# A second order of operations in level 1, and unread products in level 3 of a four-level model

## The chip, the cores and the metric

The kernel runs on the eight NeuronCores of one Trainium2 chip. Each core computes one batch item of 256 tokens by 128 features and shares nothing with the others but the weights in HBM. All eight run the same instructions. The metric is the device time in microseconds of the slowest core. Before the change it is 576.65 us in the median of three runs.

## What is computed

The model has four levels. Each adds to the stream x an attention-like branch and a feed-forward branch of the normalized stream:

```
for level in range(4):
    xn = layernorm(x)
    x  = x + attn[level](xn) + ffn[level](xn)
```

Level 0 is a gated scan beside a mixture of experts. Level 1 is a chunked delta rule beside a stack of two layers with local attention (8 heads of 64, window 64) and a gated MLP. Level 2 is a small causal attention beside a stack of six such layers (16 heads). Level 3 is an attention with relative positions (16 heads of 8) beside eight experts, of which the two best are weighed per token:

```
AC    = einsum('bhld,bhmd->bhlm', q + u_bias, k)
BD    = einsum('bhld,hrd->bhlr',  q + v_bias, r)
score = (AC + rel_shift(BD)) / sqrt(DEPTH)
out   = einsum('bhlm,bhmd->bhld', softmax(score), v)
```

One layer of the stack in level 1, which is the other place of the change:

```
q, k, v = split(shift(x) @ wqkv);  q = l2norm(q) * qs;  k = l2norm(k) * ks
q, k = rotary(q, k)
x = x + local_attention(q, k, v) @ wo
h = layernorm(shift(x)) ;  a, g = split(h @ w1 + b1)
x = x + (a * gelu(g)) @ w2 + b2
```

## The kernel before

The program is written by hand: each engine has its own list of instructions, in order, and waits on semaphores that the others raise. TensorE (PE in the rows) multiplies into PSUM, which has eight banks. ScalarE (ACT), VectorE (DVE) and GpSimd (POOL) work on what comes out, and SyncE (SP) issues the DMAs. An engine never passes an instruction that waits. The stream lies with features on partitions and tokens along the free axis.

**Level 1.** `local_stack` walks 2 layers x 2 tiles of 128 tokens = 4 units of attention (s = 0 to 3), and for each the MLP, which runs one period later. A period is a walk through the nine ticks of the table ONE_UNIT. In a tick, each engine has a list of tasks: `q:a` is the task q of this period's unit, `out:p` the task out of the period before, `turn_out:pa` the same for a task of attention. There are five periods of nine ticks, 45 in all. The tasks of attention are the projections q, k, v; their squares and norms; the rotation (rotate_q, rotate_k on VectorE, add_q, add_k on GpSimd, L1091); the scale of the unit vectors (unit_scale on ScalarE, refine on VectorE, L279 to L1179); unit_q and unit_k (L1100); their transposes turn_q and turn_k (L790) with the copies keep_q and keep_k; scores (L822, L829); less_top, the scores less their largest (L1188, L1193); the transposes of these, probs and probs2 (L790), with exps on ScalarE (L1013), all through one PSUM bank; weigh (L851); normal; turn_out; out (L867). The tasks of the MLP are after_attention (L1211), centre (L875), var (L882), norm (L1217 to L1227, writing hn), gate and up (L890, L898), gelu, hidden (L1234), down (L907) and after_mlp (L1241). ScalarE loads a table ahead of gelu and another ahead of the exponentials (1.28 us each).

The query projection of period s + 1 waits for the MLP of period s - 1, which runs in period s.

`delta_rule` runs beside the stack: 25 steps, each a group of small products (L1371, L1383, L1502) in bank 7 that another engine must copy out before the next group. `interleave` issues its steps after the ticks 4 to 28, one each, by the function pace.

**Unread products.** `busy(core, pe, at, count)` (L87) issues bf16 products of 128 x 256 whose result nobody reads, into a bank that is free at that time. The dictionary UNREAD puts them in front of some tasks of levels 1 and 2, as ("out", 0): 18, which is in front of the output projection of the first tile. Level 3 has none before.

**Level 3.** TensorE first makes two layernorms in a row (centre L302, mean of squares L305), with two products for the positions after each (L2320). Then it runs `relative_attention` in periods n = -5 to 14, two halves each; after every second half one step of the experts comes in (L2081 gate and up, L2096 down). `products(n, u, c)` issues, in half c, the scores of unit n (L2367) and the relative products of unit n + 4 (L2354, 32 rows of the array). The projections of queries and keys (L2337) come at the ends of the first periods. ScalarE and VectorE copy the relative products out of two banks in turn, and the product behind waits for that copy.

## Time and profile before

| | us |
|---|---|
| median of three runs | 576.65 |
| the three runs | 576.39, 576.65, 584.97 |
| the profiled execution: its time | 577.28 |
| its span on the slowest core (core 4) | 575.5 |
| spans of the eight cores | 572.8, 569.7, 566.2, 561.5, 575.5, 561.0, 571.3, 558.5 |
| level 1 on core 4, first centring product to level 2's | 48.49 to 163.98 |
| level 3 on core 4 | 476.22 to 575.5 |

On core 4, TensorE is busy 490.4 us (85%) of the span, VectorE 382.4 (66%), ScalarE 314.0 (55%), GpSimd 175.3 (30%). The mean granted clock of TensorE is 0.918 there, where 1 is 2.4 GHz and 0.5 is 1.2 GHz.

How to read it: a row of a timeline gives the start in us from the span's start, the duration, engine, line, operation, output and inputs, and how many instructions are merged; an f32 product is two instructions in the profile. In brackets stands how long the engine sat idle before, and what it waited for. L12 is line 12 of the kernel.

### The profile page before, as it was taken

How to read it: one execution, taken by the hardware profiler on the slowest of the kernel's cores; microseconds unless marked ns; L12 is line 12 of the kernel's file. 1: busy time of each engine (PE TensorE's matmuls, PEld its weight loads, DVE VectorE, ACT ScalarE, POOL GpSimd, SP SyncE). 2: the span in 40 equal slices, each digit the busy share in tenths (PEclk: the TensorE clock that was granted, in tenths of full speed). 3: DMA queues.
4: the chain of work that ended last, by engine and by line, in shares of the span. 5: the costliest groups of instructions: out<-in, count | busy, mean ns of one | idle time of the engine just before them, and what ended most of it. 6: DMA issues, size and time to landing. Idle time of an engine off the chain costs nothing. (4 is left out here: it accounts for less than half of the span.)

```text
span 575.5 us, 14890 instructions; the slowest of 8 cores (558.5 to 575.5 us)
## 1 busy us (share of the span) xinstructions
PE 490.4 (85%) x5904; PEld 334.0 (58%) x5904; DVE 382.4 (66%) x891; ACT 314.0 (55%) x668; POOL 175.3 (30%) x165
## 2 busy tenths in 40 slices
PE   5996578797766699999999999999999767898986
PEld 3994356565632366766666566565565553555664
DVE  4856667766357377788787876867767525627873
ACT  3643324564535286766766768778777533423442
POOL 1620333202006061441623614416245101602330
PEclk9999669997969899999999999999999866658999
DMA  8942720000021610170161133025001006268800
GB/s 220 246 167 60 185 67 21 10 1 19 2 79 28 188 40 8 25 229 9 29 202 36 30 134 104 21 64 183 12 21 36 5 1 176 98 183 242 252 0 11
DMA packets 29269, 49.60 MB, mean 86 GB/s; under 512 B 4752, under 2 KB 22032, under 8 KB 28304
## 3 DMA queue, kind: packets, MB, share of 16 engines
q1 hardware_dynamic: 28928, 48.52, 29.3%
q8 instruction: 47, 0.77, 0.6%
q14 instruction: 22, 0.18, 0.1%
q10 hardware_dynamic: 272, 0.13, 0.1%
HBM read 35.82 MB, written 6.42 MB: 73 GB/s over the span
## 5 line engine op out<-in xcount | busy, mean ns | idle before, releaser
L1091 POOL TENSOR_TENSOR s_cs<-s_cs,s_sn 128x512 f32<-128x512 f32 x56 | 70.6, 1270 | 187.2 <-DVE s_sn L1161 187.2
L1100 POOL TENSOR_TENSOR s_qn<-s_cs,s_rn 128x512 f32<-128x512 f32 x52 | 54.2, 1052 | 34.8 <-DVE s_rn L1179 34.7
L987 ACT ACTIVATE s_sq<-psum 128x512 f32<-128x512 f32 x56 | 33.4, 597 | 47.7 <-PE psum L801 47.3
L801 PE MATMUL psum<-l_wqkv,s_ya 128*128 128x512 f32 x84 | 48.6, 678 | 10.6 <-issue 3.8
L1157 DVE TENSOR_TENSOR s_cs<-psum,s_tab 128x512 f32<-128x512 f32 x56 | 38.4, 686 | 18.4 <-ACT s_sq L987 18.3
L790 PE MATMUL psum<-pack_first,s_qn 128*128 128x128 f32 x224 | 37.4, 292 | 8.6 <-DVE s_qn L1100 5.4
L801 PE MATMUL psum<-s_wqkv,s_ya 128*128 128x512 f32 x84 | 43.2, 613 | 1.0 <-DVE s_sn L1161 0.7
L1043 ACT ACTIVATE s_va<-psum 64x256 f32<-64x256 f32 x96 | 36.3, 378 | 9.6 <-PE psum L801 8.4
L1077 ACT ACT_TABLE_LOAD x32 | 41.1, 1283 | 0.6
L1172 DVE TENSOR_REDUCE s_ss<-s_sq 128x8 f32<-128x512 f32 x56 | 36.9, 680 | 3.7 <-ACT s_sq L987 3.1
L1161 DVE TENSOR_TENSOR s_sn<-psum,s_tab 128x512 f32<-128x512 f32 x56 | 38.1, 680 | 0.0
L790 PEld LDWEIGHTS psum<-pack_first,s_qn 128*128 128x128 f32 x224 | 25.6, 146 | 15.2 <-DVE s_qn L1100 5.1
L2035 POOL TENSOR_TENSOR s_expert_weights_low<-s_expert_weights,s_expert_weights_high 128x512 fp32r<-128x512 f32 (+1 forms) x16 | 24.0, 1516 | 32.3 <-ACT s_expert_weights_high L2029 19.8
L867 PEld LDWEIGHTS psum<-s_oT,s_wo 128*128 128x128 f32 x224 | 28.9, 202 | 8.4 <-issue 8.4
L867 PE MATMUL psum<-s_oT,s_wo 128*128 128x128 f32 x224 | 29.5, 286 | 1.6 <-ACT s_oT L1054 1.6
L851 PEld LDWEIGHTS psum<-s_vb,s_prT 64*32 64x32 f32 (+1 forms) x832 | 21.0, 109 | 16.3 <-issue 11.6
L801 PEld LDWEIGHTS psum<-l_wqkv,s_ya 128*128 128x128 f32 x84 | 14.4, 206 | 27.0 <-DVE s_sn L1161 15.3
L2557 POOL TENSOR_TENSOR s_sp<-s_sp,s_mx 128x1024 f32<-128x1024 f32 x8 | 15.1, 1894 | 46.3 <-DVE s_mx L2581 46.3
L2081 PE MATMUL psum<-s_expert_x_low,s_expert_weights_high 128*128 128x256 f32 x84 | 28.7, 342 | 0.4 <-DVE s_expert_hid L2182 0.4
L790 PE MATMUL psum<-pack_first,s_sp 128*128 128x128 f32 x128 | 21.3, 291 | 7.6 <-DVE s_sp L1193 5.7
L829 PE MATMUL psum<-s_kT,s_qT 64*32 64x64 f32 (+1 forms) x1664 | 26.8, 234 | 1.1 <-ACT s_kT L1028 1.1
L2096 PE MATMUL psum<-s_expert_wd,s_expert_hid 128*128 128x128 f32 x168 | 26.8, 287 | 0.5 <-DVE s_expert_hid L2182 0.5
(407 smaller groups left out, 1177.8 us busy)
## 6 DMA issues: line engine op xcount, KB each, us to landing
rel_d<-s_raw SPq DMA_DIRECT2D x8, 768.0 KB, 4.5
s_vb<-s_va SPq DMA_DIRECT2D x72, 65.0 KB, 2.0
l_wqkv<-in_l_wqkv SPq DMA_DIRECT2D x3, 1536.0 KB, 9.2
s_wqkv<-in_l_wqkv SPq DMA_DIRECT2D x3, 1536.0 KB, 10.4
s_rel<-rel_d SPq DMA_DIRECT2D x8, 512.0 KB, 5.7
s_w<-in_l_w SPq DMA_DIRECT2D x8, 384.0 KB, 9.0
s_wo<-in_l_wo SPq DMA_DIRECT2D x6, 512.0 KB, 9.3
s_expert_weights<-in_l_wg SPq DMA_DIRECT2D x8, 192.0 KB, 6.2
```

What stands on the lines that cost most here:

```text
L790: mm = pe.transpose(psum[:, TURN, cols(j, P)], src(j), ident[:, :])
L801: pe.matmul(wide_bank(kind, u), ya[:, tile(s)], wqkv[(s // 2) % 2][:, cols(i * U + g, BANK)], start=True, stop=True).then_inc(sem(done), 1)
L867: mm = pe.matmul(narrow_product, wo[:, (s // 2) % 2, i, :], oT[:, s % 2, i, :], start=(i == 0), stop=(i == 4 * U - 1), skip_group_check=True)
L987: act.activation(sq[:, kind, :], wide_bank(("q", "k")[kind], u), ACT.Square).then_inc(sem(("q_squared", "k_squared")[kind]), 1)
L1043: last = act.activation(va[DH * e:DH * e + DH, r, :].rearrange("p (c j d) -> p c j d", c=2, j=4)[:, c, :, 0:DH], src[DH * c:DH * c + DH, : ...
L1077: return lambda s: act.preload_act_table_set(name)
L1091: engine.tensor_tensor(cs[:, kind, u % 3, :], cs[:, kind, u % 3, :], sn[:, kind, u % 2, :], ALU.add).then_inc(sem(("q_sum", "k_sum")[kind] ...
L1100: engine.tensor_tensor(qn[:, kind, u % 2, :].rearrange("p (h d) -> p h d", h=8), cs[:, kind, u % 3, :].rearrange("p (h d) -> p h d", h=8), ...
L1157: dve.tensor_tensor(cs[:, kind, u % 3, :].rearrange("p (h d) -> p h d", h=8), x, over(tab[:, layer % 2, t, 2 * kind, :], [0, 8], [1, DH]), ...
L1161: dve.tensor_tensor(y.rearrange("p h (f d) -> p h f d", f=2), swapped, over(tab[:, layer % 2, t, 2 * kind + 1, :], [0, 8], [hd, 2], [1, hd ...
L1172: dve.tensor_reduce(at, sq[:, kind, :].rearrange("p (h d) -> p h d", h=8), AX.X, ALU.add).then_inc(summed, 1)
L2081: mm = pe.matmul(at, part[:, j, i, cols(ic, P)], x[:, :], start=(n == 0), stop=(n == len(terms) - 1), skip_group_check=True)
```

## The change

Three edits. First, the table ONE_UNIT gets another order on each engine, with the same tasks. The first two ticks of before and after, of nine:

```diff
-    {"tensor": "q:a k:a turn_out:pa",
+    {"tensor": "q:a",
      "scalar": "square_q:a square_k:a keep_out:pa",
-     "vector": "normal:pa rotate_q:a norms_k:a",
+     "vector": "normal:pa rotate_q:a norms_q:a norms_k:a rotate_k:a",
+     "gpsimd": "add_q:a"},
+    {"tensor": "k:a turn_out:pa out:p",
+     "scalar": "unit_scale:a",
+     "vector": "after_attention:p",
      "gpsimd": ""},
```

In the ticks after these, centre comes alone with refine and add_k; then var, v and turn_k with unit_q and norm; then turn_q and scores; then gate with less_top on VectorE, and on ScalarE the table load, gelu and the second table load in a row; then up and probs; down and probs2; weigh. Second, the numbers of the delta rule's pace change. Third, level 3 gets unread products at four places:

```diff
-            "pace": paced(4, 1, 39, 1.45), "done": (sem("kept"), len(steps))}
+            "pace": paced(4, 1, 42, 1.55), "done": (sem("kept"), len(steps))}
...
+UNREAD_IN_3 = {('norm', 0): 5, (-4, 1): 14, (-3, 0): 5, (0, 1): 9}
...
         def products(n, u, c):
             s_on, r_on = 0 <= n < N, 0 <= u < N
+            if n < 3:
+                busy(core, pe, psum[:, WEIGHED, :], UNREAD_IN_3.get((n, c), 0))
             if s_on:
                 scores_free(n, c)
...
                 for i, norm in enumerate(norms):
-                    for _ in norm["tensor"](pe):
-                        pass
+                    free = core.psum[:, 6 - i, :]
+                    for part, _ in enumerate(norm["tensor"](pe)):
+                        if part == 0:
+                            busy(core, pe, free, UNREAD_IN_3.get(("norm", i), 0))
                     for j in range(2):
                         attention["positions"](pe, 2 * i + j)
 
+                    busy(core, pe, free, UNREAD_IN_3.get(("normed", i), 0))
                     pe.wait_ge(*norm["done"])
```

The keys are a period and a half of it, so (-4, 1) is the second half of period -4. ("norm", 0) is between the two products of the first layernorm. The key ("normed", i) is not in the dictionary, so nothing is issued there.

TensorE in period -4 of level 3, before. L2081 is the last product of the experts' step, L2354 (s_rS, s_qv) the relative products, L2337 a projection:

```order
L2081 MATMUL psum<-s_expert_x_high,s_expert_weights_high 128x256
L2354 MATMUL psum<-s_rS,s_qv 128x384 x2
L2337 MATMUL psum<-stream_h,s_wq 128x256 x2
L2354 MATMUL psum<-s_rS,s_qv 128x384 x2
```

And after, where the lines of level 3 are numbered three higher:

```order
L2081 MATMUL psum<-s_expert_x_high,s_expert_weights_high 128x256
L87 MATMUL psum<-pack_first 128x256 x14
L2357 MATMUL psum<-s_rS,s_qv 128x384 x2
L2340 MATMUL psum<-stream_h,s_wq 128x256 x2
L87 MATMUL psum<-pack_first 128x256 x5
L2357 MATMUL psum<-s_rS,s_qv 128x384 x2
```

Fourteen unread products stand in front of the second pair of relative products, and five in front of the pair of the next period.

VectorE in the third period of level 1, before, from refine's last operation on (L1179); s_hn is the MLP's normed stream, s_mx and s_sp are less_top, s_delta the delta rule's copies:

```order
L1179 SCALAR_TENSOR_TENSOR s_rn<-s_rn_step,s_rn 128x16
L1211 TENSOR_TENSOR s_ym<-s_ya,psum 64x128 x2
L1100 TENSOR_TENSOR s_qn<-s_cs,s_rn 128x512
L1616 COPY s_delta_UW<-psum 128x512
L1712 COPY s_delta_oT<-psum 128x64
L1715 COPY s_delta_S<-psum 128x128
L1707 TENSOR_TENSOR s_delta_vn<-s_delta_UW,psum 64x128
L1217 SCALAR_TENSOR_TENSOR s_rough<-psum,s_cols,s_rstd 128x128
L1220 SCALAR_TENSOR_TENSOR psum<-psum,pack_first,s_inverse 128x128
L1224 SCALAR_TENSOR_TENSOR s_hn<-psum,s_rough 128x128
L1227 TENSOR_SCALAR s_hn<-s_hn,s_cols 128x128
L1188 TENSOR_REDUCE s_mx<-psum 128x8
```

And after:

```order
L1179 SCALAR_TENSOR_TENSOR s_rn<-s_rn_step,s_rn 128x16
L1616 COPY s_delta_UW<-psum 128x512
L1100 TENSOR_TENSOR s_qn<-s_cs,s_rn 128x512
L1217 SCALAR_TENSOR_TENSOR s_rough<-psum,s_cols,s_rstd 128x128
L1220 SCALAR_TENSOR_TENSOR psum<-psum,pack_first,s_inverse 128x128
L1224 SCALAR_TENSOR_TENSOR s_hn<-psum,s_rough 128x128
L1227 TENSOR_SCALAR s_hn<-s_hn,s_cols 128x128
L1712 COPY s_delta_oT<-psum 128x64
L1715 COPY s_delta_S<-psum 128x128
L1707 TENSOR_TENSOR s_delta_vn<-s_delta_UW,psum 64x128
L1188 TENSOR_REDUCE s_mx<-psum 128x8
L1193 TENSOR_TENSOR s_sp<-psum,s_mx 128x1024
```

The addition of the stream (s_ym) no longer follows refine (it stands ahead of it now), the copy of s_delta_UW goes ahead of unit_q (s_qn), and the four operations on hn ahead of the delta rule's state; the subtraction s_delta_vn still stands directly in front of the scores' tops.

TensorE later in the same period, before, from the gate products on; the rows of 64 by 128 and the like are the delta rule's:

```order
L890 MATMUL psum<-s_hn,s_w 128x128 x3
L898 MATMUL psum<-s_hn,s_w 128x128 x3
L790 MATMUL psum<-pack_first,s_sp 128x128 x4
L1383 MATMUL psum<-s_delta_S,s_delta_UW 64x128
L790 MATMUL psum<-pack_first,s_sp 128x128 x4
L907 MATMUL psum<-s_hid,s_w 128x128 x3
```

And after:

```order
L890 MATMUL psum<-s_hn,s_w 128x128 x3
L1501 MATMUL psum<-s_delta_rkd,s_delta_S 128x64
L1502 MATMUL psum<-s_delta_intraT,s_delta_vn 128x64
L1383 MATMUL psum<-s_delta_vn,s_delta_written_t 128x128
L898 MATMUL psum<-s_hn,s_w 128x128 x3
L790 MATMUL psum<-pack_first,s_sp 128x128 x4
L1383 MATMUL psum<-s_delta_S,s_delta_UW 64x128
L907 MATMUL psum<-s_hid,s_w 128x128 x3
L790 MATMUL psum<-pack_first,s_sp 128x128 x4
```

The delta rule's next step comes between gate and up, and the down products (L907) stand ahead of the second turning of the probabilities (L790, s_sp).

## Rows read from the trace of the kernel before

**Rows 1.** Spans view: us from first to last instruction, mean granted TensorE clock

```profile
core 4: 575.5 us, clock 0.918
...
core 7: 558.5 us, clock 0.951
```

**Rows 2.** Windows, core 4: stretch, length, busy us PE PEld DVE ACT POOL, clock, DMA

```profile
495.00:521.00 26.00, 26.00 (x81) 15.17 (x80) 9.72 (x23) 6.16 (x13) 3.86 (x4) 0.50 0.52 158
```

**Rows 3.** Windows, core 7, level 3

```profile
484.00:493.00 9.00, 7.87 (x24) 4.67 (x26) 5.44 (x17) 2.65 (x6) 5.64 (x5) 0.50 0.21 87
494.00:558.00 64.00, 54.51 (x478) 37.92 (x476) 42.55 (x84) 25.94 (x54) 15.14 (x8) 0.98 0.51 155
```

**Rows 4.** Timeline of TensorE, core 4: start, us, instruction, [idle before <-releaser]

```profile
476.22 1.19 PE L302 MATMUL psum<-stream_x,pack_first 128*128 128x256 f32 x2 [2.85 <-PEq L128]
477.89 1.22 PE L305 MATMUL psum<-s_raw,pack_first 128*128 128x256 f32 x2 [0.47 <-ACT s_raw L310]
...
490.33 0.91 PE L2354 MATMUL psum<-s_rS,s_qv 32*128 32x384 f32 x4 [0.79 <-DVE s_qv L2565]
...
491.87 0.28 PE L2081 MATMUL psum<-s_expert_x_high,s_expert_weights_high 128*128 128x256 f32 x1
493.50 0.98 PE L2354 MATMUL psum<-s_rS,s_qv 32*128 32x384 f32 x4 [1.34 <-ACT s_raw L2501]
494.41 2.05 PE L2337 MATMUL psum<-stream_h,s_wq 128*128 128x256 f32 x4
...
502.28 2.08 PE L2337 MATMUL psum<-stream_h,s_wk 128*128 128x256 f32 x4
...
509.88 2.08 PE L2337 MATMUL psum<-stream_h,s_wk 128*128 128x256 f32 x4
```

**Rows 5.** Timeline of TensorE, core 7, level 3

```profile
467.53 1.19 PE L302 MATMUL psum<-stream_x,pack_first 128*128 128x256 f32 x2 [2.85 <-PEq L128]
...
485.13 1.72 PE L2354 MATMUL psum<-s_rS,s_qv 32*128 32x384 f32 x4 [2.19 <-ACT s_raw L2501]
...
494.17 1.13 PE L2337 MATMUL psum<-stream_h,s_wk 128*128 128x256 f32 x4
...
498.27 1.13 PE L2337 MATMUL psum<-stream_h,s_wk 128*128 128x256 f32 x4
...
507.52 0.48 PE L2367 MATMUL psum<-s_kS,s_qu 32*128 32x256 f32 x1 [1.05 <-DVE s_sp L2576]
```

**Rows 6.** Timeline of core 4: unread products at full, then at half clock

```profile
89.06 2.13 PE L87 MATMUL psum<-pack_first 128*128 128x256 bf16 x18
...
166.66 2.34 PE L87 MATMUL psum<-pack_first 128*128 128x256 bf16 x10
```

**Rows 7.** Timeline of core 4, third period of level 1, TensorE and VectorE

```profile
105.99 1.98 PE L801 MATMUL psum<-s_wqkv,s_ya 128*128 128x512 f32 x4
...
111.62 1.27 DVE L281 SCALAR_TENSOR_TENSOR s_rn_step<-s_ss,s_rn_step 128x16 f32<-128x16 f32 x1
...
116.93 0.43 PE L1383 MATMUL psum<-s_delta_S,s_delta_UW 128*64 128x128 f32 x2
...
117.40 0.29 DVE L1707 TENSOR_TENSOR s_delta_vn<-s_delta_UW,psum 64x128 f32<-64x128 f32 x1 [0.53 <-PE psum L1383]
...
117.83 1.10 PE L829 MATMUL psum<-s_kT,s_qT 64*64 64x128 f32 x32
...
119.53 1.22 DVE L1188 TENSOR_REDUCE s_mx<-psum 128x8 f32<-128x1024 f32 x1
...
124.17 0.83 PE L907 MATMUL psum<-s_hid,s_w 128*128 128x128 f32 x6
...
127.10 1.98 PE L801 MATMUL psum<-s_wqkv,s_ya 128*128 128x512 f32 x4
```

**Rows 8.** Timeline of core 4, fourth period of level 1

```profile
140.38 1.99 PE L829 MATMUL psum<-s_kT,s_qT 64*64 64x128 f32 x32
...
144.90 1.28 ACT L1013 ACT_TABLE_LOAD   x1
```

More of the change, by code:

```diff
@@ L550 @@
 ONE_UNIT = (
-    {"tensor": "q:a k:a turn_out:pa",
+    {"tensor": "q:a",
      "scalar": "square_q:a square_k:a keep_out:pa",
-     "vector": "normal:pa rotate_q:a norms_k:a",
-     "gpsimd": ""},
-    {"tensor": "",
-     "scalar": "unit_scale:a",
-     "vector": "norms_q:a",
-     "gpsimd": "add_q:a add_k:a"},
-    {"tensor": "v:a out:p",
-     "scalar": "keep_v:a",
-     "vector": "rotate_k:a refine:a after_attention:p unit_q:a",
-     "gpsimd": "unit_k:a"},
-    {"tensor": "centre:p turn_q:a var:p",
+     "vector": "normal:pa rotate_q:a norms_q:a norms_k:a rotate_k:a",
[3 more added lines that the diff above has]
+     "vector": "after_attention:p",
+     "gpsimd": ""},
+    {"tensor": "centre:p",
+     "scalar": "",
+     "vector": "refine:a",
+     "gpsimd": "add_k:a"},
+    {"tensor": "var:p v:a turn_k:a",
+     "scalar": "norm_square:p norm_scale:p",
+     "vector": "unit_q:a norm:p",
+     "gpsimd": "unit_k:a"},
+    {"tensor": "turn_q:a scores:a",
+     "scalar": "keep_k:a keep_v:a keep_q:a",
+     "vector": "",
+     "gpsimd": ""},
+    {"tensor": "gate:p",
+     "scalar": "gelu_set:p gelu:p exp_set:p",
+     "vector": "less_top:a",
+     "gpsimd": ""},
+    {"tensor": "up:p probs:a",
+     "scalar": "exps:a exps2:a",
+     "vector": "hidden:p",
+     "gpsimd": ""},
+    {"tensor": "down:p probs2:a",
+     "scalar": "",
+     "vector": "after_mlp:p",
+     "gpsimd": ""},
+    {"tensor": "weigh:a",
      "scalar": "",
      "vector": "",
-     "gpsimd": ""},
-    {"tensor": "turn_k:a",
-     "scalar": "norm_square:p keep_q:a keep_k:a",
-     "vector": "",
-     "gpsimd": ""},
-    {"tensor": "scores:a",
-     "scalar": "",
-     "vector": "norm:p less_top:a hidden:p",
-     "gpsimd": ""},
-    {"tensor": "gate:p up:p probs:a",
-     "scalar": "norm_scale:p gelu_set:p gelu:p",
-     "vector": "",
-     "gpsimd": ""},
-    {"tensor": "probs2:a down:p",
-     "scalar": "exps:a exps2:a",
-     "vector": "",
-     "gpsimd": ""},
-    {"tensor": "weigh:a",
-     "scalar": "exp_set:p",
-     "vector": "after_mlp:p",
      "gpsimd": ""},
```

## Prediction

> **What bounds the kernel now.** I read the spans and mean clocks of all cores first, because the metric is the slowest of eight cores that do the same work. They spread from 558.5 to 575.5 us, and the slower a core, the lower its mean granted TensorE clock: 0.951 at 558.5 us and 0.918 at 575.5 us, the two ends of the eight [rows 1]. So 17 us of the slowest core are no work of its own. The windows say where part of them goes. Core 4 spends 26 us of level 3, from 495 to 521, at granted clock 0.50, the lower of the two levels (1.2 of 2.4 GHz), and TensorE is busy in all 26.00 of them [rows 2]. Core 7 has the same stage, and its low stretch there is 484 to 493; from 494 to 558 it has 0.98 [rows 3]. The timeline of TensorE then shows what ran before the fall. On core 4 the routing products end near 492.15, and the next products (L2354) start at 493.50, after 1.34 us idle behind ScalarE's copy of the raw scores [rows 4]; core 7 sat idle 2.19 us at the same place, before 485.13 [rows 5]. The clock falls within two microseconds of that gap on both cores. Level 3 takes 575.5 - 476.22 = 99.3 us on core 4 and 558.5 - 467.53 = 91.0 us on core 7: 8.3 of the 17 us lie here. The projections count it out: from one (L2337) to the next it is 509.88 - 502.28 = 7.60 us at half clock and 498.27 - 494.17 = 4.10 us at full clock [rows 4, 5]. TensorE sets the pace there.
>
> Level 1 is bound otherwise: by a chain through four engines that is walked once per tile, with two tiles' work interlaced. One period runs from one query projection to the next, 127.10 - 105.99 = 21.1 us [rows 7].
>
> **Level 3: the 33 products that nobody reads.** They stand at four places. One costs about 2.13/18 = 0.118 us at full clock and 2.34/10 = 0.234 us at half clock [rows 6].
> - Five behind the first centring product. Level 3 starts at half clock, so they take 5 x 0.234 = 1.17 us; the wait for ScalarE's square that they fill is 0.47 us (L305 in rows 4), and I price what is left at 0.6 us with the last product's drain. The bounds are 0 and 1.2.
> - Fourteen in the gap in front of the second pair of relative products: 14 x 0.118 = 1.65 us against a gap of 1.34 us on core 4 and 2.19 on core 7, so 0.3 us on core 4, nothing on core 7. What stands behind them on TensorE is that pair, then the second query projection, and ScalarE and VectorE wait for both.
> - Five more in front of the next relative products: there TensorE has no idle time on either core, so 5 x 0.118 = 0.6 us.
> - Nine in front of the second score products of the first unit: 1.06 us. Core 7 has a wait of 1.05 us for VectorE's added scores a little later (507.52), but those scores themselves come after the nine, so the wait moves along; I take 1.0, with bounds 0 and 1.1.
>
> Sum of the cost: 0.6 + 0.3 + 0.6 + 1.0 = 2.5 us at full clock. At half clock it would be 0.6 + (3.3 - 1.3) + 1.2 + 2.1 = 5.9 us.
>
> What they buy is the clock. No row of before shows level 3 with it held, so I put it together from pieces that ran at full clock: start to second query projection 494.41 - 476.22 = 18.2 us (core 4, its own half clock at the start left in), two projection periods of 4.1 us, and from the last key projection to the end 558.5 - 498.27 = 60.2 us (core 7). That is 86.6 us against 99.3 on core 4, a gain of 12.7; less 2.5, net 10.2. The ends of the range are a gain of 99.3 - 91.0 = 8.3 (the stretch only shortens to core 7's) less 2.5, and 12.7 with all products hidden.
>
> Why I believe that the clock holds: at full clock the same mix of products with its small gaps stays at 0.98 for 64 us [rows 3], and at half clock the same mix, without a gap, stays low for 26 us [rows 2]. So the state is kept by whatever it was when the mix began, and it is lost at one gap, which fourteen full-array products now fill. That inference is the weakest link of the sum.
>
> The Trainium skill (TensorE: Matmul & The Clock Gate, "What's actually happening") says that throttled is the default and that activity releases it. By that rule alone core 4's unbroken 26 us should have been released soon after they began, and the unread products would buy nothing there; the trace disagrees, with 26.00 us busy at 0.50 [rows 2]. By the rule the result would be the cost alone, by the row it is the gain above; I go by the row.
>
> **Level 1: the second order.** The number of instructions stays; the new numbers of the delta rule's pace change nothing, since its 25 steps are issued at ticks 4 to 28 under either (the second rate would begin at tick 39 or 42). What moves, by the steps of the third period [rows 7]:
> - The four operations that finish the normed stream (hn) go ahead of the tops of the scores. Before, the score products ended at 117.83 + 1.10 = 118.93 and the tops began at 119.53: 0.6 us to win. But a step of the delta rule now stands between score products and tops on both engines, and VectorE waits for its product (0.43 us) and does its subtraction (0.29): the 0.6 us are given back. In the first period that step is the delta rule's first: its products run in front of the tops, and I count 0.3 us lost, an estimate with no row of its own.
> - The second turning of the probabilities moves behind the down products, 0.83 us of TensorE, of which about 0.6 is seen; in exchange the stream of the MLP is ready sooner, which nobody waits for, since the next query projection also stands behind the weighing.
> - The attention's output projection moves ahead of the value projection, and the value projection into a wait for the unit keys. In the second period 18 unread products stand in front of that output projection; they now start ahead of it and of the wait for the rotated keys. I count 0.6 us won there, a choice between 0 and the 2.13 us that they take [rows 6].
> - The two table loads of ScalarE are issued one behind the other around gelu, so that the exponentials find their table. In the fourth period the scores were ready only at 140.38 + 1.99 = 142.37, and the exponentials waited for a load that ended at 144.90 + 1.28 = 146.18 [rows 8]; the delta rule is over by then and gives nothing back. With the value projection out of the way and the load hidden I count 1.4 us.
>
> Sum: + 0.3 - 0.6 + 0 - 1.4 = -1.7 us. The bounds are + 2 (each of four periods pays the 0.6 once more) and - 5 (1.2 us in every period).
>
> VectorE's refining step (L281) took 1.27 us beside GpSimd's sum of the keys [rows 7]; in the new order the stream's addition stands between, so it starts 0.6 us later and ends with GpSimd as before. The Trainium skill (SBUF — State Buffer, "Who interferes with whom") says that a VectorE operation with two SBUF inputs contends with a GpSimd one that reads SBUF; by that rule a refining step with nothing beside it would save about 1 us per period, by the order it saves none, and my sum has none.
>
> **Sum.** 575.5 - 10.2 - 1.7 = 563.6 us for the span; the profiled execution's time was 577.28, 1.8 above its span: 565.4. The median of the runs shown is 576.65, 0.6 below that execution: 564.8.
>
> **The rivals.**
> - The clock still falls on some core. Eight cores must all hold it, and the smaller gaps (0.79 us before the first relative products, L2354 at 490.33 in rows 4) stay. If the slowest core then has core 7's short stretch, level 3 is 91.0 + 2.5 = 93.5 us, 5.8 below core 4's: 576.65 - 5.8 - 1.7 = 569.2 us. For it: both cores shown fell, one with a gap of 1.34 us alone. Chance 0.22.
> - The unread products don't touch the clock, and are only work. Then a core like core 4 pays 5.9 us: 576.65 + 5.9 - 1.7 = 580.9 us, slower than before. It decides if the fall at 495 comes in spite of the fourteen. For it: 26 us of work didn't lift the clock. Chance 0.12. The Trainium skill's rule above ends near here.
> - Level 1 gets slower: VectorE takes the stream's addition ahead of the refining step, so a late output projection now holds up the attention. If it is late by 3 us in three periods, and the waits cost clock as well, that is 9 to 12 us, 574 to 577 with the level 3 gain and above 588 without. Against it: the output projection ends near the end of the key rotation, within 0.7 us, in my schedule. Chance 0.06.
> - Forecast: the clock holds on all cores, 558 to 568 us. Chance 0.60.
>
> **How the numbers follow.** The range of 80% goes from 558 (level 1 at its better end, products hidden) to 577 (short stretch on the slowest core and level 1 at its worse end, or part of the second rival). About 2% is what a measurement of this kernel can tell from no change: 565.1 us and below is faster. Some 0.75 of the forecast's chance lies below that, 0.45; the rest of it, the first rival and most of the second are within 2%; slower needs 588 and has 0.05.
>
> **What would show it.** Right: granted clock near 1.00 from about 490 to the end on all cores; projections of level 3 at 4.1 us distance; level 3 in 87 to 90 us; the idle time in front of the second relative pair gone; spans of the cores within 10 us; level 1 1 to 3 us shorter. Wrong: a long 0.50 stretch with TensorE at 100% on any core; periods of level 1 over 21.5 us with VectorE idle in front of the stream's addition.

## The result, and the profile after

The changed kernel takes 560.41 us in the median of four runs (559.65 to 561.18), the kernel before 576.68 beside it. The ratio is 0.973 with a 95% interval of 0.9698 to 0.9762: 16.3 us or 2.7% faster. I had forecast 564.8 us, so the gain is 4.4 us larger than that. In some executions the cores of one die run longer at a lower clock; all ratios and their intervals leave these out, medians and ranges do not, and cores 2 and 3 in the profiles of e4 and e9, which are such a case, are left out of what is said of single cores.

Where it came from is read by level, from the first L302 of one level to that of the next. The profiled execution after is 560.53 us, its slowest core is core 2.

| us | before, core 4 | after, core 2 | difference | forecast | mean of 8 cores, before and after |
|---|---|---|---|---|---|
| up to level 1 | 48.49 | 48.84 | +0.35 | 0 | |
| level 1 | 115.49 | 111.06 | -4.43 | -1.7 | 114.3, 109.6 |
| level 2 | 312.24 | 309.17 | -3.07 | 0 | 307.1, 308.2 |
| level 3 | 99.28 | 89.13 | -10.15 | -10.2 | 96.7, 89.4 |
| span | 575.5 | 558.2 | -17.3 | -11.9 | 567.1, 556.0 |

Spans view of the kernel after (the counterpart of [rows 1]): span and mean granted clock.

```profile
core 2: 558.2 us, clock 0.943
...
core 6: 552.4 us, clock 0.963
```

The eight cores now lie within 5.8 us, where they lay within 17. Level 2 was not touched. Its mean over the cores grew by 1.1 us; that the slowest core has 3.1 us less there only says that another core is the slowest. So the surplus over the forecast that has a cause is level 1's.

Windows of core 2 after, level 3 (the counterpart of [rows 2, 3]; stretch, length, busy us of PE, PEld, DVE, ACT and POOL, then the clock):

```profile
484.00:487.00 3.00, 3.00 (x15) 2.41 (x15) 2.68 (x11) 1.18 (x3) 3.00 (x4) 0.50 0.47 129
488.00:554.00 66.00, 60.03 (x514) 41.49 (x512) 46.05 (x91) 27.33 (x57) 18.57 (x11) 1.00 0.56 160
```

The half clock lasts less than 4 us instead of 27, and the granted clock is 1.00 for the 66 us behind it. The timeline of TensorE shows something that I had not foreseen (counterpart of [rows 4, 5]):

```profile
482.88 0.91 PE L2357 MATMUL psum<-s_rS,s_qv 32*128 32x384 f32 x4 [0.79 <-DVE s_qv L2570]
...
484.08 0.42 PE L2081 MATMUL psum<-s_expert_x_high,s_expert_weights_low 128*128 128x256 f32 x1
...
485.15 2.71 PE L87 MATMUL psum<-pack_first 128*128 128x256 bf16 x14
487.79 0.91 PE L2357 MATMUL psum<-s_rS,s_qv 32*128 32x384 f32 x4
488.63 1.13 PE L2340 MATMUL psum<-stream_h,s_wq 128*128 128x256 f32 x4
...
493.28 1.13 PE L2340 MATMUL psum<-stream_h,s_wk 128*128 128x256 f32 x4
...
497.38 1.13 PE L2340 MATMUL psum<-stream_h,s_wk 128*128 128x256 f32 x4
```

On this core the clock has fallen ahead of the fourteen products: the expert products at 484.08 already take 0.42 us instead of 0.28. The fourteen start at 485.15 at half clock and take 2.71 us, and what follows them runs at full clock (1.13 us for a projection, not 2.05). Here the fall was not prevented, it was ended. Cores 0 to 4 look like this one. On cores 6 and 7 the fourteen found the clock up (they take 1.70 us) and it stayed up. Core 5 is the third kind:

```profile
479.65 1.70 PE L87 MATMUL psum<-pack_first 128*128 128x256 bf16 x14
482.68 0.98 PE L2357 MATMUL psum<-s_rS,s_qv 32*128 32x384 f32 x4 [1.33 <-ACT s_raw L2506]
483.59 1.73 PE L2340 MATMUL psum<-stream_h,s_wq 128*128 128x256 f32 x4
485.12 1.27 PE L87 MATMUL psum<-pack_first 128*128 128x256 bf16 x5
```

There the fourteen ran at full clock and were over early, 1.33 us of the wait for ScalarE were left behind them, and the clock fell in the next projection (1.73 us). From about 487, an instant behind the five products, it was back. The projections are 497.38 - 493.28 = 4.10 us apart, as foreseen.

Level 1 after, third period on core 2 (counterpart of [rows 7]; its query projection starts at 104.55):

```profile
111.49 0.18 DVE L281 SCALAR_TENSOR_TENSOR s_rn_step<-s_ss,s_rn_step 128x16 f32<-128x16 f32 x1
...
115.80 1.10 PE L829 MATMUL psum<-s_kT,s_qT 64*64 64x128 f32 x32 [0.26 <-ACT s_qT L1020]
117.31 0.29 DVE L1707 TENSOR_TENSOR s_delta_vn<-s_delta_UW,psum 64x128 f32<-64x128 f32 x1 [2.26 <-PE psum L1383]
117.63 1.22 DVE L1188 TENSOR_REDUCE s_mx<-psum 128x8 f32<-128x1024 f32 x1
```

And the fourth (its query projection starts at 124.64; counterpart of [rows 8]):

```profile
136.61 1.10 PE L829 MATMUL psum<-s_kT,s_qT 64*64 64x128 f32 x32 [0.26 <-ACT s_qT L1020]
137.78 1.23 DVE L1188 TENSOR_REDUCE s_mx<-psum 128x8 f32<-128x1024 f32 x1 [3.35 <-PE psum L829]
139.98 1.28 ACT L1077 ACT_TABLE_LOAD   x1
141.27 0.60 ACT L1013 ACTIVATE s_prT<-psum 128x512 f32<-128x512 f32 x1
```

The same two steps in the fourth period of the kernel before, on core 5, which has full clock there, unlike core 4 of [rows 8] (its reciprocal of that period stands at 127.65, that of core 2 after at 125.07):

```profile
139.49 1.10 PE L829 MATMUL psum<-s_kT,s_qT 64*64 64x128 f32 x32 [0.26 <-ACT s_kT L1028]
141.33 1.22 DVE L1188 TENSOR_REDUCE s_mx<-psum 128x8 f32<-128x1024 f32 x1
```

Periods are read from one reciprocal of a unit's row sums (L1200) to the next, which each period has once. On core 2 after:

```profile
105.29 0.21 DVE L1200 RECIPROCAL s_inv<-psum 128x8 f32<-128x8 f32 x1
125.07 0.21 DVE L1200 RECIPROCAL s_inv<-psum 128x8 f32<-128x8 f32 x1
```

These two give 19.78 us for the third. The first runs from the first centring product to the first reciprocal. The means over eight cores, for all kernels of this study (the third period is the same on all cores within 0.02 us in most of them):

| us | first | second | third | fourth | level 1 |
|---|---|---|---|---|---|
| before | 34.1 | 23.9 | 20.8 | 21.1 (20.35 on two cores at full clock) | 114.3 |
| after | 34.1 | 21.4 | 19.8 | 19.45 | 109.6 |
| e3, e6 (second order, also e11, e12) | 33.7 to 34.0 | 21.0 to 21.2 | 19.8 | 19.45 | 108.4 to 109.0 |
| e5 keys early | 34.1 | 27.8 | 20.8 | 21.2 (20.33) | 118.4 |
| e7 queries first | 33.3 | 21.8 | 20.3 | 18.7 | 108.5 |
| e8 refine first | 34.1 | 24.0 | 21.6 | 21.7 | 116.0 |
| e9 keys and output projection early | 34.0 | 22.6 | 20.2 | 18.9 | 110.3 |

The same order of level 1 gives 114.3 and 114.9 us in two profiles (before, e2) and 108.4 to 109.8 in eight (after, e1, e3, e4, e6, e10, e11, e12), so a difference of 1 us between two single profiles says nothing here.

### The profile page after: what moved, and what is told of

It reads as the page before. It is cut to its first block and busy times, and to the rows that moved or that the text cites. A ratio compares the mean times of both kernels' runs of the same rounds, so it can differ in the third digit from the quotient of the medians.

```text
span 558.2 us, 14953 instructions; the slowest of 8 cores (552.4 to 558.2 us)
## 1 busy us (share of the span) xinstructions
PE 479.5 (86%) x5937; PEld 328.1 (59%) x5937; DVE 378.1 (68%) x891; ACT 310.4 (56%) x665; POOL 175.8 (32%) x165
## 5 line engine op out<-in xcount | busy, mean ns | idle before, releaser
L1100 POOL TENSOR_TENSOR s_qn<-s_cs,s_rn 128x512 f32<-128x512 f32 x52 | 54.7, 1063 | 36.3 <-DVE s_rn L1179 36.3
L790 PE MATMUL psum<-pack_first,s_qn 128*128 128x128 f32 x224 | 36.3, 286 | 8.2 <-POOL s_qn L1100 6.3
L790 PEld LDWEIGHTS psum<-pack_first,s_qn 128*128 128x128 f32 x224 | 25.1, 143 | 16.3 <-POOL s_qn L1100 7.1
L867 PEld LDWEIGHTS psum<-s_oT,s_wo 128*128 128x128 f32 x224 | 27.1, 192 | 9.4 <-issue 9.4
L851 PEld LDWEIGHTS psum<-s_vb,s_prT 64*32 64x32 f32 (+1 forms) x832 | 21.3, 111 | 17.9 <-issue 13.4
L867 PE MATMUL psum<-s_oT,s_wo 128*128 128x128 f32 x224 | 27.9, 276 | 3.3 <-ACT s_oT L1054 2.4
L2081 PE MATMUL psum<-s_expert_x_low,s_expert_weights_high 128*128 128x256 f32 x84 | 27.7, 329 | 0.4 <-DVE s_expert_hid L2182 0.4
L851 PE MATMUL psum<-s_vb,s_prT 64*32 64x65 f32 (+1 forms) x832 | 25.7, 229 | 2.2 <-issue 1.4
L829 PEld LDWEIGHTS psum<-s_kT,s_qT 64*32 64x32 f32 (+1 forms) x1664 | 20.9, 109 | 9.4 <-ACT s_kT L1028 4.2
```

Of the source, the lines that this page charges most:

```text
L790: mm = pe.transpose(psum[:, TURN, cols(j, P)], src(j), ident[:, :])
L829: mm = pe.matmul(psum[W * w:W * w + W, SCORES + e, cols(j, KW)], qT[rows, u % 2, j, cols(w, W)], kT[rows, key_slot(u), j, t * P + W * w:t ...
L851: mm = pe.matmul(psum[W * w:W * w + W, OUT + e, cols(j, DH + 1)], prT[rows, u % 2, key + W * w:key + W * w + W], src[rows, r, at:at + DH + 1],
L867: mm = pe.matmul(narrow_product, wo[:, (s // 2) % 2, i, :], oT[:, s % 2, i, :], start=(i == 0), stop=(i == 4 * U - 1), skip_group_check=True)
L1100: engine.tensor_tensor(qn[:, kind, u % 2, :].rearrange("p (h d) -> p h d", h=8), cs[:, kind, u % 3, :].rearrange("p (h d) -> p h d", h=8), ...
L2081: mm = pe.matmul(at, part[:, j, i, cols(ic, P)], x[:, :], start=(n == 0), stop=(n == len(terms) - 1), skip_group_check=True)
```

## The experiments

### The two halves of the change

**e1, the second order alone.**

```diff
-UNREAD_IN_3 = {('norm', 0): 5, (-4, 1): 14, (-3, 0): 5, (0, 1): 9}
+UNREAD_IN_3 = {}
```

> The changed kernel with the dictionary of level 3 empty: only level 1's second order is left. Theory (the two edits are independent, and level 3's low clock is what the unread products take away): level 1 as in the changed kernel, 109.6 us in the mean of the cores (before: 114.3), level 3 as before, 96.7 us in the mean with stretches of granted clock 0.50 for 9 to 34 us on most cores and L2340 (query and key projections) 7.6 us apart there. Time 576.7 - 4.5 = 572 us. Rival (the shorter level 1 shifts where the clock stands, and level 3 holds its clock without unread products): level 3 at 90 us, 564 us or less.

Measured: 569.65 us, ratio to before 0.9883 (0.9849 to 0.9916). Level 1 108.8 us in the mean, level 3 98.0, with a half-clock stretch of 17 to 31 us on all eight cores. Core 7 has 27.00 of 27 us busy at 0.50:

```profile
486.00:513.00 27.00, 27.00 (x86) 16.07 (x86) 9.80 (x21) 6.47 (x15) 3.21 (x3) 0.50 0.49 161
```

**e2, the unread products alone.** The table ONE_UNIT and the pace numbers are those of before, the dictionary stays.

> The changed kernel with the first order of level 1 (and its old pace numbers): only level 3's unread products are left. Theory: level 3 at 89.4 us in the mean of the cores, its half clock 3 to 4 us long, level 1 at 114.3 us; time 560.4 + 4.5 = 565 us. Rival (part of the gain belongs to both edits together): 570 us or more.

Measured: 569.0 us, ratio 0.9836 (0.9792 to 0.988). Level 1 114.9 us, level 3 89.45. By level, both fit the first theory: each half acts in its own level only. The time is 4 us above what I expected, and the sum of the two gains in the medians, 6.3 + 7.0 = 13.3 us against 575.97 beside them, falls short of 16.3. The ratios don't show that: 0.9883 x 0.9836 = 0.972, where the whole change has 0.973. So no part of the gain is seen that needs both edits. The four executions of e2 lie between 564.76 and 573.73 us.

### Which of the unread products act

**e3, the fourteen alone, and e4, the nineteen others alone.**

```diff
-UNREAD_IN_3 = {('norm', 0): 5, (-4, 1): 14, (-3, 0): 5, (0, 1): 9}
+UNREAD_IN_3 = {(-4, 1): 14}                                # e3
+UNREAD_IN_3 = {('norm', 0): 5, (-3, 0): 5, (0, 1): 9}      # e4
```

> The changed kernel with the fourteen unread products in front of the second relative pair alone; those of the norm (5), of period -3 (5) and of the first scores (9) are gone. My prediction's step (the clock is lost at that one gap, the rest only costs 2.2 us): the long stretch of 0.50 stays away on all cores, and the time is 560.4 - 2 = 558.5 us. Rival (the five behind it or the nine carry the clock too): some cores fall for 9 to 30 us, 565 to 572 us.

> The changed kernel without the fourteen, the other nineteen unread products kept. My step: the clock falls at the gap of 1.3 to 2.2 us in front of the second relative pair as before, for 9 to 30 us, and the nineteen cost up to twice as much there: 572 to 575 us. Rival (nineteen elsewhere do as well): 560 us or less.

Measured, e3: 562.27 us (ratio 0.9736, 0.9692 to 0.978), the profiled execution 557.86. Level 3 87.3 to 88.0 us on all eight cores, 87.7 in the mean, so 1.7 below the changed kernel's. Core 1 never falls in it:

```profile
472.00:542.00 70.00, 63.01 (x526) 43.37 (x525) 50.65 (x108) 31.98 (x67) 25.05 (x16) 1.00 0.52 165
```

It is not the only one. On cores 0, 1, 3, 5, 6 and 7 the fourteen run at full clock, as here on core 0, and no fall comes behind them; on cores 2 and 4 they take 2.88 and 2.68 us, since the clock had fallen just ahead of them.

```profile
480.94 1.70 PE L87 MATMUL psum<-pack_first 128*128 128x256 bf16 x14
```

e4: the ratio is 0.9755 (0.9703 to 0.9808), but it rests on two of six executions, 559.59 and 564.25 us; the other four took 570 to 579, and the median of all six is 571.49 us. The time alone doesn't tell e4 from e3, whose ratio is about the same; the levels of single cores do. Of six cores, four have level 3 in 89.5 to 91.1 us and lost the clock for 3 to 7 us only; cores 1 and 7 lost it for 27 and 17 us and take 99.8 and 95.1. Cores 4 and 1 side by side, first the five products of period -3 (TensorE), then the clock behind them:

```profile
482.11 1.72 PE L2357 MATMUL psum<-s_rS,s_qv 32*128 32x384 f32 x4 [0.64 <-ACT s_raw L2506]
485.63 1.27 PE L87 MATMUL psum<-pack_first 128*128 128x256 bf16 x5
...
488.00:549.00 61.00, 55.89 (x493) 39.27 (x492) 42.33 (x83) 26.55 (x56) 15.16 (x8) 1.00 0.52 162
```

```profile
483.20 1.72 PE L2357 MATMUL psum<-s_rS,s_qv 32*128 32x384 f32 x4 [1.98 <-ACT s_raw L2506]
486.71 1.27 PE L87 MATMUL psum<-pack_first 128*128 128x256 bf16 x5
...
481.00:506.00 25.00, 23.02 (x68) 13.09 (x68) 10.08 (x27) 6.18 (x13) 6.32 (x6) 0.50 0.40 121
```

Both cores had fallen before the five. On core 4, with a gap of 0.64 us, the clock is back at 488; on core 1, with one of 1.98 us, the same five did not bring it back, and it stayed down until 507. On cores 0, 5 and 6 it came back while the five ran or within 1 us of them, on core 7 it did not, so four of six. Five unread products can end a low stretch, and don't do it every time.

**e9, fourteen in the middle of the low stretch** (its level 1 is told below):

```diff
-UNREAD_IN_3 = {('norm', 0): 5, (-4, 1): 14, (-3, 0): 5, (0, 1): 9}
+UNREAD_IN_3 = {(-2, 1): 14}
```

> Two edits read apart by level. Level 1: the first order with norms_q and rotate_k in the first tick (as in e5), and now the output projection of the tick before the delta rule's next product too (out right behind turn_out on TensorE, after_attention in the second tick on VectorE). New theory (the second period's 2.9 us need both: the keys' rotation ahead of the delta rule's copies, and the output projection ahead of the delta rule's product that waits for them): second period 21.0 to 22.3 us where e5 had 26.7 to 28.6 and the kernel before 23.3 to 24.3; third period 21.1 to 20.5, fourth 20.7 to 20.3. Rival (the gain needs the new order of the later ticks): second period 24 us or more. Level 3: no unread products but fourteen in period -2, second half, in the middle of the long half-clock stretch of before. If unread products lift a fallen clock: the stretches that begin near 20 us after level 3's start end within 4 us of them, 17 us long or less, level 3 at 94 us in the mean or less. If they only keep a clock that has not fallen: stretches of 24 to 31 us as in e1, level 3 at 98 us plus up to 3.

Windows of core 0, and between them the fourteen on its TensorE:

```profile
483.00:502.00 19.00, 17.60 (x57) 10.55 (x56) 9.29 (x27) 5.22 (x11) 6.83 (x6) 0.50 0.33 114
```

```profile
500.21 2.94 PE L87 MATMUL psum<-pack_first 128*128 128x256 bf16 x14
```

```profile
502.00:503.00 1.00, 1.00 (x7) 0.62 (x5) 0.00 (x0) 0.00 (x0) 0.00 (x0) 0.62 0.01 4
```

After 19 us at half clock it comes back in the last microsecond of the fourteen (0.62 in 502 to 503), and the next pair runs at full clock. Cores 1, 4 and 5 do the same: the fourteen take 2.80 to 3.11 us there, 1.70 is full clock. On cores 6 and 7 they take 1.87 and 2.14 us, so the clock returned as they began, and whether they did it can't be told.

The clock also comes back by itself (after 10 to 31 us in the kernel before), so the coincidence needs a measure. The four cores fell 14.6 us into the level. Three cores of other kernels fell within 0.2 us of that point and had no fourteen products on the way (core 5 of e1, core 2 of e5, core 1 of e4); they stayed low for 27 us, these four for 20.5. Core 5 of e1:

```profile
482.00:509.00 27.00, 25.07 (x76) 14.82 (x76) 12.03 (x33) 7.41 (x16) 7.54 (x7) 0.50 0.41 138
```

Level 3 is 95.5 to 96.5 us on these six cores of e9; I had put it at 94 or less, but the fall costs what it costs before the cure comes. The time of e9's one execution is 575.24 us. That unread products lift a fallen clock is shown on four cores; that they can only keep an unfallen one is ruled out.

**e10, e11, e12: the changed kernel again, the fourteen alone again, the fourteen with the five of period -3.** e10 has no edit, e11 is the kernel of e3, and e12:

```diff
-UNREAD_IN_3 = {('norm', 0): 5, (-4, 1): 14, (-3, 0): 5, (0, 1): 9}
+UNREAD_IN_3 = {(-4, 1): 14, (-3, 0): 5}
```

> The changed kernel once more, as the measure for the two runs beside it: 560 to 561 us, level 3 at 89.4 us in the mean of the cores.

> The kernel of e3 (fourteen unread products in level 3 alone) beside the changed one: if the other nineteen are only work, 1.7 us faster, 558.5 us, and all cores at 87.7 us in level 3; if they are needed against a fall on single cores, its slowest core is 4 to 10 us slower in some executions and its median 562 us.

> The fourteen and the five of period -3; the five of the norm and the nine of the first scores gone. By the cost (0.6 us for the five): level 3 at 88.3 us. If the five keep the single cores from falling, it beats both others: 559 us. If they are only work, 0.6 us above the kernel with the fourteen alone.

| | median us | lowest, highest | ratio to before, interval | level 3, mean |
|---|---|---|---|---|
| e10 | 560.19 | 556.86, 573.86 | 0.9734 (0.969 to 0.9777) | 89.2 |
| e11 | 558.27 | 557.01, 567.83 | 0.9706 (0.9677 to 0.9734) | 87.5 |
| e12 | 557.70 | 557.15, 560.41 | 0.9701 (0.9674 to 0.9728) | 87.8 |

e12 is 2.5 us under the changed kernel in the median, with the least scatter, but the intervals overlap, so the median alone doesn't prove it; level 3, shorter by 1.3 us in the mean of its cores, does for its part. The five cost nothing that can be seen: the cores of e11 and of e12 both take 87.3 to 87.9 us, but for one core of e12 at 89.8. So the 1.6 us between e10 and e11 go to the five of the norm and the nine of the first scores; nothing in these profiles shows them to do anything but work. Why the five of period -3 may be worth having shows in e7, which has the fourteen alone. Core 0 there is the twin of core 5 of the changed kernel:

```profile
481.61 1.70 PE L87 MATMUL psum<-pack_first 128*128 128x256 bf16 x14
484.78 0.98 PE L2357 MATMUL psum<-s_rS,s_qv 32*128 32x384 f32 x4 [1.46 <-ACT s_raw L2506]
485.69 1.78 PE L2340 MATMUL psum<-stream_h,s_wq 128*128 128x256 f32 x4
```

The same 1.70 us, a wait of 1.46, the fall in the next projection (1.78); but no five behind it, and the clock stays down until 507: 97.2 us for level 3, where core 5 of the changed kernel had 91.3. That is one of 40 cores in the five profiles with the fourteen alone (e3, e6, e7, e8, e11). Of 24 cores in the three profiles with all 33 (after, e2, e10), two fell there, core 5 of the changed kernel and core 3 of e2, and both were back within 1 us of the five. These three cores speak for the five as the cure of this fall; a single core without them can't settle how much they are worth.

**All profiles together.** How the clock went around the fourteen, in all nine profiles that have them in period -4 (after, e2, e3, e6, e7, e8, e10, e11, e12), beside the three that have no unread product in level 3 (before, e1, e5). The gap is the idle time in front of the second pair of relative products, where the fourteen stand:

| cores | no unread products | with the fourteen |
|---|---|---|
| all | 24 | 72 |
| fell ahead of the gap, 14.5 to 14.9 us into the level | 2, low for 27 us | 21, back while the fourteen ran |
| fell at the gap or behind it | 22, low for 10 to 31 us | 3 |
| did not fall | 0 | 48 |

The fourteen take 1.70 us on the 51 cores where the clock was up, and 2.65 to 2.88 us on the 21 where it had fallen. So they do both: where they found the clock up, it stayed up on 48 of 51 cores, and where it was down, it came back.

### Level 1

e5 edits the kernel before; e6, e7 and e8 edit e3. Only the table ONE_UNIT is changed. e5 has two executions, the others one each.

**e5, norms_q and rotate_k in the first tick of the first order:**

```diff
-     "vector": "normal:pa rotate_q:a norms_k:a",
+     "vector": "normal:pa rotate_q:a norms_q:a norms_k:a rotate_k:a",
...
-     "vector": "norms_q:a",
+     "vector": "",
...
-     "vector": "rotate_k:a refine:a after_attention:p unit_q:a",
+     "vector": "refine:a after_attention:p unit_q:a",
```

> The kernel before with one edit in level 1's first order: norms_q and rotate_k stand in the first tick, behind norms_k, instead of one and two ticks later, so that VectorE squares up and rotates the keys ahead of the delta rule's copies that come in between ticks. New theory (the second period's gain is the rotation of the keys, which stood 2.5 us later behind two delta steps' copies): periods, where the clock is full, 24.2 to about 21.7 us in the second, 21.1 and 20.7 us unchanged in the third and fourth; level 1 112 us in the mean of the cores instead of 114.3. My prediction's step (the second period gains by the place of the output projection behind its 18 unread products, 0.6 us): second period 24.2 us unchanged. Level 3 as before, time 574 us.

Measured: 576.59 us beside 576.72 before, second period 27.8 us, 4 longer instead of 2.5 shorter. Levels 2 and 3 happened to be shorter by 1.3 and 1.6 us in the mean of the cores, which hides most of the loss. The theory fell as put. Core 4, second period (its query projection starts at 83.04):

```profile
89.11 1.26 POOL L1091 TENSOR_TENSOR s_cs<-s_cs,s_sn 128x512 f32<-128x512 f32 x1 [1.12 <-DVE s_sn L1161]
89.26 1.26 DVE L1665 TENSOR_TENSOR s_delta_ND<-s_delta_N,s_delta_near 128x128 f32<-128x128 f32 x1
90.66 0.57 PE L1371 MATMUL psum<-s_delta_TD,s_delta_ND 64*64 64x64 f32 x8 [4.36 <-DVE s_delta_ND L1665]
...
95.82 1.06 PE L867 MATMUL psum<-s_oT,s_wo 128*128 128x128 f32 x8
96.92 0.58 DVE L1211 TENSOR_TENSOR s_ym<-s_ya,psum 64x128 f32<-64x128 f32 x2 [4.29 <-PE psum L867]
```

The keys were rotated early, but the delta rule's operation (L1665) moved behind them, beside GpSimd's sum, and took 1.26 us. TensorE stood 4.36 us for it, with the value projection, 18 unread products and the output projection queued behind; VectorE stood 4.29 us for that output projection, with the unit queries (L1100) behind. The scales had been ready since 92.62.

**e9, the same and the output projection ahead of that product** (out at the end of the first tick on TensorE, after_attention in the second on VectorE). Second period 22.6 us, in place of 27.8 in e5 and 23.9 before; third 20.2, fourth 18.9. On core 0 the output projection runs at 87.05, in front of the delta rule's product at 89.98 that waits 1.50 us. I had expected 21.0 to 22.3 and the cores have 22.1 to 23.1: the two edits together bring about half of the second period's 2.5 us. The rival, that nothing comes without the order of the later ticks, is out.

More is in this run than I asked of it. Its third and fourth periods have 20.2 and 18.9 us, 0.6 and 2.2 us less than before (0.8 of the 2.2 are a low stretch of before), and level 1 as a whole 110.3 us. That is 4.0 us less than before, where the second order brings 4.6 to 5.9, and the turnings, the norm and the table loads are all left in the first order. The fourth period shows how. The stream's addition stands ahead of the refining here too, so L281 runs after GpSimd's sum has ended and takes 0.18 us, and unit_q (L1100) begins sooner and takes 0.69 us instead of 1.14. The scores of core 0 begin 136.27 - 125.85 = 10.42 us behind the reciprocal, against 139.49 - 127.65 = 11.84 on core 5 of before; the 1.42 us between them are all that the period gains there (20.35 to 18.93). No run tells the moves of this table apart. The scores of e9:

```profile
136.27 1.10 PE L829 MATMUL psum<-s_kT,s_qT 64*64 64x128 f32 x32 [0.26 <-ACT s_kT L1028]
```

**e6, after_mlp back behind weigh** (559.98 us):

```diff
-     "vector": "after_mlp:p",
+     "vector": "",
...
-     "vector": "",
+     "vector": "after_mlp:p",
```

> Second order of level 1 with the fourteen unread products alone in level 3 (as in e3), and after_mlp back in the last tick, behind weigh. New theory (in the third period of before, the next query projection at 21.11 us waited for the MLP's addition, which VectorE did only at 20.27 behind two operations of the delta rule): third period 20.08 to 20.8 us, second 20.90 to 21.6, fourth unchanged at 19.84. My prediction's step (nobody waits for that stream): all periods unchanged within 0.1 us. Time within 2 us of e3 either way.

All periods unchanged to 0.02 us where the clock is the same (third 19.77, fourth 19.45). Nobody waits for that stream, as my prediction had it, and the theory I formed later is out.

**e7, the queries turned first** (565.41 us, with the core that fell, see above): turn_q and turn_k change places on TensorE, keep_q and keep_k on ScalarE.

> As e3, with the two turnings in front of the scores exchanged: the queries' first (turn_q with v in the tick, turn_k in front of scores), and the copies on ScalarE to match. New theory (0.6 us of the third period were won in front of the scores because GpSimd's unit keys end 0.5 to 0.7 us ahead of VectorE's unit queries there, so their turning starts earlier): scores 0.3 to 0.6 us later after the period's start than 11.24, third period 20.4 to 20.7 us. Rival (the turnings are late in any order, and the 0.6 us come from the value projection's place): 20.08 us unchanged.

The third period grows by 0.55 us on every core, as expected. The scores start 115.34 - 103.55 = 11.79 us after the query projection on core 6, against 113.36 - 102.12 = 11.24 on core 0 of e3. The scores of e7, and behind them those of e3:

```profile
115.34 1.10 PE L829 MATMUL psum<-s_kT,s_qT 64*64 64x128 f32 x32 [0.26 <-ACT s_kT L1028]
```

```profile
113.36 1.10 PE L829 MATMUL psum<-s_kT,s_qT 64*64 64x128 f32 x32 [0.26 <-ACT s_qT L1020]
```

Not expected was the rest: the second period grows by 0.8 us, the fourth shrinks by 0.75 and the first by 0.5, so that level 1 is the same, 108.5 us. Which one should go first depends on which of VectorE (queries) and GpSimd (keys) ends its unit vectors (L1100) first, and that changes: in the third period of e3's core 0 the keys are ready at 110.56 and the queries at 111.12, in the fourth of e7's core 6 the queries at 132.27 and the keys at 133.18.

**e8, refine ahead of after_attention:** VectorE's order of before the change in this place.

> As e3, with refine ahead of after_attention on VectorE, as before the change: its middle operation (L281) then runs beside GpSimd's sum of the keys again. My prediction's step (the contention is not saved by the new order, since refining starts later instead): L281 at 1.2 to 1.3 us instead of 0.17 to 0.18, but the refined scales ready within 0.2 us of e3, and the periods unchanged or 0.2 us shorter; level 1 107.5 to 108.5 us in the mean. Rival (the contention was worth 1 us in each period): periods longer by 1 us, level 1 at 111 to 112 us.

Measured: 564.62 us, level 1 116.0 in the mean: 7.5 us lost, more than the whole change had won there. Third period on core 4 (its query projection starts at 107.12):

```profile
112.76 1.25 DVE L281 SCALAR_TENSOR_TENSOR s_rn_step<-s_ss,s_rn_step 128x16 f32<-128x16 f32 x1
114.05 0.17 DVE L1179 SCALAR_TENSOR_TENSOR s_rn<-s_rn_step,s_rn 128x16 f32<-128x16 f32 x1
114.14 0.58 DVE L1211 TENSOR_TENSOR s_ym<-s_ya,psum 64x128 f32<-64x128 f32 x2
114.86 0.46 PE L875 MATMUL psum<-s_ym,pack_first 128*128 128x128 f32 x2 [2.42 <-DVE s_ym L1211]
117.14 0.60 PE L790 MATMUL psum<-pack_first,s_qn 128*128 128x128 f32 x4
```

The refined scales are ready 114.22 - 107.12 = 7.10 us into the period, 0.2 earlier than in e3 (7.31): that step of the prediction holds, and the rival's reason with it falls. But the stream's addition (L1211) comes behind L281's 1.25 us, the centring product waits 2.42 us for it, and in the second order the squares (L882), the value projection and the first turning are queued behind that centring. The turning starts 10.02 us into the period instead of 8.58 and the scores 12.65 instead of 11.24. The contention costs, by way of another queue than the one I looked at.

## Why the prediction was right, and where it was not

**Level 3.** The forecast of this level was right to 0.1 us: 89.1 us, and 89.13 measured on the slowest core. The unread products were priced at 2.5 us; e3 against after puts the nineteen at 1.7, where I had 0.6 + 0.6 + 1.0 = 2.2. The excess is the five of period -3 (0.6 us forecast, nothing seen between e11 and e12). The pieces put together from two cores, 86.6 us with the clock held, meet 87.3 to 88.0 of e3.

The mechanism was right in one half. The sentence was: "it is lost at one gap, which fourteen full-array products now fill". Where the clock was still up when the fourteen began, it stayed up on 48 of 51 cores, and without them it fell on all 22 cores where it was still up at that point. What failed is "one gap". On 21 of 72 cores, five of the eight in the first profile, the clock was lost ahead of the fourteen, behind the smaller gaps that I had listed in the first rival, and it came back while they ran. On three cores it was lost behind them, and the five of period -3 stand where it came back on two of these. No row of before could show this, as its eight cores all fall at the gap or behind it. That the sum came out so close is luck in part: a fall that is lifted so soon costs about 0.5 us (87.9 us on cores 2 and 4 of e3, 87.3 on cores 1 and 5), which my sum did not have, and the products cost about as much less than I had.

The rival that unread products don't touch the clock is out. The Trainium skill (TensorE: Matmul & The Clock Gate, "What's actually happening") has throttled as the default and activity as what releases it. Core 7 of e1 was busy for 27.00 of 27 us at 0.50, which that rule alone does not fit. e9 agrees with it in part, as there work on TensorE did release the clock; but it was the fourteen bf16 products, after 19 us of the kernel's own f32 products had not.

**Level 1.** Forecast -1.7 us, measured -4.4 on the slowest cores and -4.7 in the mean. This is the term that was mis-sized. Part by part:
- First period: +0.3 forecast, nothing or less measured (34.1 before and after, 33.7 to 34.0 with the same order in e3, e6, e11 and e12).
- Third period: 0 forecast, -1.0 measured. The 0.6 us in front of the tops are given back as foreseen: idle 119.53 - 118.93 = 0.60 us before [rows 7], 117.63 - 116.90 = 0.73 after, with the delta rule's subtraction (L1707) in between. I missed 0.6 us ahead of the scores, 11.84 us before and 11.25 after; in this order it hangs on turning the keys first (e7: 0.55 us), and e9 wins as much by another way. I also missed 0.56 us behind the tops: the weighing (L851) begins 125.74 - 119.53 = 6.21 us after them before and 123.29 - 117.63 = 5.66 after. The down products, which I had put down as a cost of "about 0.6" in front of the second turning (and then left out of the sum), now run ahead of that turning; before, they stood between it and the weighing, together with three products of the delta rule. The rows of core 2 after:

```profile
121.18 0.94 PE L907 MATMUL psum<-s_hid,s_w 128*128 128x128 f32 x6
...
123.29 0.27 PE L851 MATMUL psum<-s_vb,s_prT 128*64 128x65 f32 x1
```

- Fourth period: -1.4 forecast; -0.9 where the clock is full in both (20.35 to 19.45), and -1.7 in the mean, since on six cores the kernel before had a low stretch there (136 to 143 on core 4) that after has not. The table load was not the reason. It ran right behind gelu in both orders, and the exponentials still wait for its end (139.98 + 1.28 = 141.26, and they start at 141.27). The tops are the larger part: they follow the scores by 137.78 - 137.71 = 0.07 us now and did by 141.33 - 140.59 = 0.74 before. The norm's four operations now stand ahead of the scores, and the delta rule, which took that saving back in the third period, is over. The scores themselves begin only 0.3 us sooner (11.54 us behind the reciprocal, from 11.84). Both e7 and e9 have shorter fourth periods, 18.7 and 18.9 us: turning the keys first costs 0.75 us in this period, and the moves of e9, which leave the norm behind the scores, are worth 1.42.
- Second period: -0.6 forecast, -2.5 measured. The place was right (the output projection and its 18 unread products ahead of a wait), the size was not, and I had the wrong wait: it is the delta rule's product behind L1665, not the rotated keys. e5 and e9 show that this needs the keys' rotation and the output projection moved together, and brings 1.3 us; e8 shows that the order of addition and refining carries at least as much. How the 2.5 us split between them stays open, as the parts are not additive.
- The refining step: "my sum has none" was wrong in effect. The scales are not ready sooner in the third period, yet 7.5 us hang on the step's place in e8, through the centring product, and e9, whose fourth period is 1.42 us shorter, has the same order of the two. The Trainium skill (SBUF — State Buffer, "Who interferes with whom") has a VectorE operation with two SBUF inputs contend with a GpSimd one that reads SBUF; the rows agree, 0.18 us for L281 alone (111.49 on core 2 after) and 1.25 beside GpSimd (112.76 in e8). The rows price the operation, and who stood behind it had to be read from the queues.

**Level 2** was forecast as unchanged and is so in the mean.

## What to carry to other kernels

When a row in an in-order queue gets longer or is moved, follow every engine that waits for something behind it, not only the one that waits for its own result. When an order of operations is changed in many places at once, try the smallest part of it alone: here the few moves of e9 gave 4.0 us, most of what the whole table gave. A low clock should be dated by the duration of the products themselves, and on all cores: it may fall at several places, and unread products put at one of them can both keep the clock and bring it back. Of unread products, keep those that a run shows to act: here fourteen or nineteen of 33.

## What the runs showed of the hardware

- Fourteen unread bf16 products of 128 x 256 brought the granted clock from 0.50 to 1.00 while they ran, after 19 us in which the kernel's own products, 17.60 of 19 us busy, had not (e9, core 0). Five did it on core 4 of e4 and not on core 1.
- The reverse case: TensorE busy for 27.00 of 27 us at 0.50 (e1, core 7).
- The granted clock is not always one of the two levels: cores 2 and 3 of e4 have 0.81 through most of level 3, core 2 without a change from 496 to 564:

```profile
540.00:560.00 20.00, 18.54 (x179) 14.24 (x178) 10.55 (x23) 7.73 (x16) 4.06 (x3) 0.81 0.01 2
```

- An elementwise product of two 128 x 128 SBUF operands on VectorE (L1665) took 1.26 us beside a GpSimd sum of 128 x 512, and 0.29 without one (the first row from e5, the second from e3):

```profile
86.98 0.29 DVE L1665 TENSOR_TENSOR s_delta_ND<-s_delta_N,s_delta_near 128x128 f32<-128x128 f32 x1
```
